# The result of a two-layer convolution, stored in pieces of 8 KB instead of 4 KB

### What does this kernel compute?

```python
def reference(x, L0_conv_w, L1_conv_weight, L1_conv_bias):   # x: (8, 8, 1024, 1024) float32
    # layer 0: group norm (4 groups), a 13 x 13 convolution of each channel by itself, reflect padding
    x = x + _L0_conv_ref(_gn(x), L0_conv_w)
    # layer 1: group norm, a 3 x 3 convolution over all 8 channels with weights binarized to
    # sign(w) * mean(abs(w)), edge padding, and a bias
    x = x + _L1_conv_ref(_gn(x), L1_conv_weight, L1_conv_bias)
    return x
```

### What does the change do?

The units in the middle of the image are stored to `y2` with the two rows that lie in one partition, 14 apart in the image, behind each other: 112 pieces of 8 KB, where there were 2 x 112 of 4 KB. The first unit and the last keep their stores. The host puts the rows back in order.

```diff
                 elif len(windows(u)) == 2:
-                    act.dma_start(y2[q:q + 2 * STEP, :, :].rearrange("(w r) c e -> (r c) w e", w=2),
-                                 out[C:P - C, :].rearrange("p (w e) -> p w e", w=2)).then_inc(stored[u % 4], 16)
+                    act.dma_start(y2[q:q + 2 * STEP, :, :].rearrange("r c e -> (r c e)").rearrange("(p e) -> p e", e=UC),
+                                 out[C:P - C, :]).then_inc(stored[u % 4], 16)
...
-    out = np.stack([np.asarray(r.results[core]["y2"]) for core in range(CORES)]).reshape(CORES, H, C, CB, J_OUT)
+    out = np.stack([np.asarray(r.results[core]["y2"]) for core in range(CORES)])
+
+    pairs = out[:, 2 * STEP + 1:2 * STEP * (UNITS - 1) + 1].reshape(CORES, UNITS - 2, STEP, C, 2, W)
+    rows = [out[:, :2 * STEP + 1], pairs.transpose(0, 1, 4, 2, 3, 5).reshape(CORES, -1, C, W),
+            out[:, 2 * STEP * (UNITS - 1) + 1:]]
+    out = np.concatenate(rows, axis=1).reshape(CORES, H, C, CB, J_OUT)
     return np.ascontiguousarray(out.transpose(0, 2, 1, 4, 3)).reshape(CORES, C, H, W)
```

### What did one profiled run look like?

One profiled execution on the slowest core, in us unless ns is written; L12 is line 12 of the kernel. 1 busy time (PEld: TensorE's weight loads), 2 busy tenths in 40 slices (PEclk: granted clock), 3 DMA queues, 4 the chain that ended last, 5 costly groups with the idle time before them and its releaser, 6 DMA issues.

```text
span 640.9 us, 8034 instructions; the slowest of 8 cores (627.0 to 640.9 us)
## 1 busy us (share of the span) xinstructions
PE 542.3 (85%) x2914; PEld 238.4 (37%) x2914; DVE 531.2 (83%) x583; ACT 411.1 (64%) x453; POOL 154.3 (24%) x69
## 2 busy tenths in 40 slices
PE   0029898999887999898999999679998998988986
PEld 0013333344333344343444344235444444444443
DVE  4789999799999799999899963768777777777784
ACT  0056667398576496785777884567576675766760
POOL 1045533535435335244454420000000000000000
PEclk9999999799998899999999999689999999999999
DMA  8976989869888779765556656999999999999987
GB/s 251 312 217 172 307 237 237 224 173 269 233 241 250 210 204 265 219 191 162 134 139 177 172 141 154 253 258 329 318 324 308 344 322 313 340 298 329 334 291 232
DMA packets 113132, 158.32 MB, mean 247 GB/s; under 512 B 7373, under 2 KB 86093, under 8 KB 113093
## 3 DMA queue, kind: packets, MB, share of 16 engines
q1 hardware_dynamic: 104160, 124.26, 70.0%
q10 hardware_dynamic: 8933, 33.56, 14.0%
HBM read 77.90 MB, written 67.11 MB: 226 GB/s over the span
## 4 chain that ended last, share of the span: by engine, by line
PE 35%; DMA 26%; DVE 24%; SPq 6%; issue 5%; ACT 3%; DVEq 0%; ACTq 0%
PE acc L397 24%; DMA x<-y 21%; DVE halves L758 7%; PE acc L413 6%; DVE xbn L679 5%; DVE yst L771 4%; SPq L292 4%; DMA x<-in_xb 3%; PE acc L478 3%; DVE yst L847 2%; ACT halves L592 2%; SPq L253 2%; DMA y<-yst 1%; ACT x L597 1%; DVE weights L743 1%
## 5 line engine op out<-in xcount | busy, mean ns | idle before, releaser
L397 PE MATMUL acc<-halves,weights 128*128 128x512 f16 x1152 | 267.8, 389 | 16.3 <-DVE yst L771 9.0
L478 PE MATMUL acc<-x,sign 128*128 128x512 f16 x584 | 179.5, 390 | 24.0 <-ACT x L618 17.2
L397 PEld LDWEIGHTS acc<-halves,weights 128*128 128x128 f16 x1152 | 109.6, 99 | 171.4 <-issue 30.8
L830 DVE TENSOR_TENSOR x<-halves,x 128x2048 f16<-128x2048 f32 (+2 forms) x39 | 84.1, 2157 | 49.2 <-ACT x L597 43.3
L758 DVE SCALAR_TENSOR_TENSOR halves<-x,gain,halves 128x1040 f16<-128x1040 f32 x64 | 111.0, 1735 | 15.5 <-ACT halves L522 15.3
L365 POOL TENSOR_TENSOR mixed<-x 128x1040 f32<-128x1040 f32 x32 | 69.0, 2155 | 191.0 <-DVE halves L758 182.3
L592 ACT ACTIVATE halves<-x,shift_n,gain_y 128x2048 f32<-128x2048 f32 (+1 forms) x35 | 72.5, 2072 | 57.6 <-DMA x<-y 57.5
L539 ACT ACTIVATE square_buf<-yst,unlevel 128x1024 f16<-128x1024 f32 x64 | 73.0, 1140 | 50.1 <-DVE yst L771 50.1
L771 DVE SCALAR_TENSOR_TENSOR yst<-acc,unscale,half 128x1024 f32<-128x1024 f32 x64 | 81.4, 1272 | 13.2 <-issue 5.4
L365 POOL TENSOR_TENSOR x<-x 128x1040 f32<-128x1040 f32 x32 | 84.9, 2654 | 27.0 <-DVE mv L689 24.3
L679 DVE BATCH_NORM_STATS2 xbn<-x 128x6 f32<-128x508 f32 (+1 forms) x128 | 79.9, 666 | 13.4 <-DMA x<-in_xb 13.4
(11 more groups left out here) (83 smaller groups left out, 364.9 us busy)
## 6 DMA issues: line engine op xcount, KB each, us to landing
x<-y SPq DMA_DIRECT2D x73, 512.0 KB, 23.0
y<-yst SPq DMA_DIRECT2D x32, 1024.0 KB, 5.9
x<-in_xb SPq DMA_DIRECT2D x56, 520.0 KB, 6.0
y<-yst ACTq DMA_DIRECT2D x26, 896.0 KB, 11.8
sides<-halves SPq DMA_DIRECT2D x192, 65.0 KB, 3.7
y<-mixed ACTq DMA_DIRECT2D x9, 896.0 KB, 11.8
x<-in_xb SPq DMA_DIRECT2D x8, 585.0 KB, 5.4
bandf<-in_band SPq DMA_DIRECT2D x8, 384.0 KB, 5.1
```

Source lines behind the costliest of these rows:

```text
L397: mm = nc.tensor.matmul(sums(part)[:, a:a + 4, :], wt[k % 2][:, w:w + P], part_rows(src[r])[:, a:a + 4, j:j + J_OUT], start=starts and j = ...
L478: mm = nc.tensor.matmul(out, wt, src[:, c0 + tap - 1:c1 + tap - 1, 1:1 + J_OUT], start=first, stop=last)
L830: nc.vector.tensor_tensor(dst[:, ws, 1, cs, 1:1 + J_OUT], src, dst[:, ws, 0, cs, 1:1 + J_OUT], ALU.subtract).then_inc(ready, 1)
```

### How fast was the old version?

| | |
|---|---|
| median of 3 runs | 646.63 us |
| the profiled execution | 642.66 us, its slowest core's span 640.9 us |
| layer 1, 460 to 620 us (160 us), busy: TensorE | 142.8 us |
| the same stretch: VectorE, ScalarE | 119.6 us, 112.3 us |
| the same stretch: additions L847, each one unit | 27 |
| the same stretch: DMA, all queues | 325 GB/s |
| issue to landing there: loads `x<-y`, stores `y<-yst` | 24.0 us, 11.8 us (medians) |
| granted TensorE clock from 460 to 620 us | 1.00 |

### What was predicted before the run?

The prediction took the DMA engines, 98% busy in the second stage, as the bound. Saving 0.09 us a unit over 35 units, 3 us in all, gave 643.6 us, with a range of 637 to 649 us.

### What happened to the run time?

New time over old: 1.0115, so slower.

The changed kernel took 655.17 us, the median of 5 runs, against 646.63 us before: a ratio of 1.0115, with a 95% interval of 1.0088 to 1.0142. The medians lie 8.5 us apart. One of the five runs (680.98 us) was in a slower state, with a lower clock on one die, and is left out of the ratio.

A forecast was written before the change was run, and what follows sets the result against it.

The forecast's parts named there:

- the transfers set the pace of layer 1: Second stage, from about 430 us: DMA engines set the pace, queues taking 98% of engine time; a chain round takes 37.5 us.
- an 8 KB packet is a little cheaper than two of 4 KB: Middle stores: one 8 KB packet takes 0.32 us against 0.335 us for two, from a fixed part of about 0.013 us.
- have no idle time to lose: Second stage: engines 98% busy between 460 and 620 us, the reason given for thinking less of the slower case.
- all of the 3 us saved lies on the path: Second stage: 0.09 us saved a unit over 35 units, freed engine time going to the loads the chain waits for.
- The other side that was named: Second stage: longer store packets delay loads, units a third of a microsecond longer, some 11 us, 657 us; slower given 0.19.
- the 2 us more on a load: Second stage, in the slower case: loads of 28 us land 2 us later, some 11 us in all.
- nothing moves if shared memory and not the engines sets a packet's time: Store packets, second stage: if shared memory sets their 0.157 us, no change; within 0.3% was given 0.33.
- the stores have slack: Second stage: three units of compute lie between a store and the reuse of its tile.

### Why was the prediction wrong?

The main cause: a store's turn on a DMA engine became twice as long as a load's, so stores rushed ahead of loads, and what was a steady mix of reads and writes became bursts of stores with loads alone between them. Loads alone held the engines for 25% of the time at 244 GB/s, and the rate of the stage fell from 323 to 310 GB/s. A unit moves 256 x 4,096 + 112 x 8,192 bytes, 1.97 MB, which takes 6.1 us at the one rate and 6.35 us at the other; 0.25 us over some 35 units is 9 us, near the 8.5 us that was measured (655.17 us against 646.63 us). It is the sizes' ratio that counts: with loads in 8 KB too the kernel took 643.97 us against 642.73 us; with stores of 4 KB and loads of 2 KB it took 651.65 us, with a fifth of the time left to loads alone. The ratio lowers the rate in one direction only: with stores of 2 KB and loads of 4 KB the loads hardly ever stood alone, the rate stayed at 323 GB/s, and the time lost (647.25 us against 642.95 us) lay in the first nine additions of layer 1, where VectorE waited for stores.

- **That the transfers set the pace of layer 1** held: the chain that ended last still went from load to load, and its loads grew from 27.5 to 29.8 us on average. That the engines' own work for each packet was this pace did not hold. With pieces of 8 KB on both sides a unit's packets need 4.64 us of all sixteen engines instead of 4.77 us, with stores of 2 KB 4.90 us, and a unit in the middle of layer 1 took 6.12 us and 6.04 us, against 6.11 us before.
- **That an 8 KB packet is a little cheaper than two of 4 KB** held as a price: 0.309 us against 2 x 0.159 us where nothing waits, 0.009 us saved, not 0.013. It was worth nothing. With equal pieces of 8 KB on both sides, where the saving exists for loads and stores alike, the kernel was 0.2% slower than before, not faster.
- **The step that failed: the engines, 98% busy, "have no idle time to lose", and so all of the 3 us saved lies on the path and longer turns of the stores cost nothing.** A busy share of 98% was read as work. Per core, 5880 load packets and 5155 store packets of 4 KB lay between 460 and 600 us; at 0.159 us each that is 1755 us, 78% of 16 x 140 us. The other fifth was packets that waited, most of them loads (0.233 us on average instead of 0.159). Cheaper packets only lengthened that wait: with 8 KB on both sides the loads' waiting rose from 19% to 22% of the engines' time. And the waiting depends on the mix: after the change it rose from 20% to 26% in all, as store packets now waited too (0.367 us instead of 0.309).
- **The other side that was named** (a store packet holds an engine twice as long, loads land later, 657 us) is what happened: 655.17 us, the chain's loads 2.3 us longer on average. It was thought unlikely for the wrong reason. That its price came out near is partly luck, since the 2 us more on a load were supposed and not derived. One part of it is to be mended: later loads alone would not slow a stage whose engines are always at work; the total rate fell.
- **That nothing moves if shared memory and not the engines sets a packet's time** was named too. 0.159 us is also what a 4 KB packet takes when nothing waits, so the price as such was the packet's own. But the rate of 321 to 323 GB/s, the same with equal pieces of either size and with stores of 2 KB, looks like a limit on bytes. Whether that lies in the memory no run here shows.
- **That the stores have slack** held, and it is why landing in 10.2 us instead of 11.8 brought nothing: nobody was waiting for them.
- **The new order in memory** had no part: with it and pieces of 4 KB the kernel took 642.86 us against 642.95 us.

The Trainium skill, "DMA: Bandwidth & Descriptors", section "Queues, rings and completion order", says that each engine goes round the queues that have work, a packet of several descriptors at a time. (A packet of the profile is one piece.) The trace agrees with turns that do not count bytes: while both queues were active, stores held 6.2 engines to the loads' 9.6 with equal pieces, and 8.8 to 7.4 with store pieces twice as large. How many pieces make a turn no run here shows.

What stays open is why loads alone are slow: a 4 KB load packet took 0.264 us on average in those stretches, against 0.159 us when it waits for nothing. Loads alone are not that slow everywhere: before the change, from 10 to 40 us, where loads of the input in pieces of 4,160 bytes stood alone, each core moved 291 to 311 GB/s. Whether the wait is in the memory or in the engine was not tried.

### What carries over to other kernels?

Where two queues share saturated DMA engines, give their transfers pieces of the same size; no run here gained by unequal ones, not even with the larger pieces on the side that the chain waits for, which cost 0.6%. Look at the shares of both queues over time, not at the price of one transfer. A busy share near 100% does not mean that cheaper packets help: compare a packet's mean time with its time when nothing waits, and ask whether the pace follows that work at all. Here it did not, with 4.64 to 4.90 us of work in a unit of 6.1 us.

### What was not expected of the hardware?

- Loads alone, all sixteen engines busy, brought 244 GB/s a core, while loads and stores mixed brought up to 353 GB/s in the same stage of the same run.
- A turn goes by pieces: halving the loads' pieces alone, with no byte moved more, made the stores take 9.2 engines to the loads' 7.1 while both were active, and the kernel took 1.5% longer; halving the stores' pieces made the loads land in 9.9 us instead of 24.
- Loads cut into halves of 64 partitions, 8 rows of 8 channels each, had 8 load packets or fewer in flight 97% of the time or more and made the kernel 9% slower, 701 us. The Trainium skill, "DMA: Bandwidth & Descriptors", section "Why a DMA increments its semaphore by 16 and not by 1", says that a transfer is spread over the largest number of engines, up to 16, that divides the slowest dimension of both sides. The source here has 8 rows there, and the trace agrees with 8 engines; with 16 rows in one DMA of the same pieces the loss was gone (643.97 us).
